# Half-row weight quantisation on 128 partitions, and early maxima inside the first projection

### What is the reference?

```python
x = x + attn_a(layernorm(x))      # 16 heads of 16, causal softmax, T = 1024, D = 256
x = x + ffn(layernorm(x))         # fp4_linear(silu(fp4_linear(x, w_gate)) * fp4_linear(x, w_up), w_down)
x = x + attn_b(layernorm(x))      # rotary; local window of 128 and every 64th key
x = x + ffn(layernorm(x))         # the same weights again

def fp4_quant_dequant(x):         # of x and of w, along the last dimension, blocks of 16
    scale = maximum(max(abs(xb), axis=-1) / 6.0, 1e-12)
    return GRID[searchsorted(MID, abs(xb / scale))] * sign(xb) * scale
```

### What does the change do?

w_gate and w_up are viewed as 1408 half-rows of 128 and laid on 128 partitions in 11 groups (1408 columns) where they lay as 704 rows on 88 partitions in 8 groups (2048 columns). Their transposes become 11 of 128x128 for each matrix in 3 turns, and the copy out of PSUM takes the two halves of a row apart. The maxima of the first 512 queries of the first head group (11 units), their turning and the cutting of their rows are issued inside projection A. The tiles of projection A get other places in SBUF, the values of its second half other PSUM banks, the stores of the last two chunks go to ScalarE's queue, two of four memsets go between the parts, and the first row loads go ahead of the loads of the second head group. The costs in the plan are changed, so that the order of attention A is planned anew.

```diff
-WROWS = 88
+HALF_ROWS = F * DC // P
+WCOLS = F * DC
 class Weights:
-        self.sources = {"g": (w_gate, 8), "u": (w_up, 8), "d": (w_down, 2)}
-        self.rows = {"g": WROWS, "u": WROWS, "d": P}
-        self.cols = {"g": 8 * D, "u": 8 * D, "d": 2 * F}
+        halves = [w.rearrange("r (c k) -> (r c) k", c=DC) for w in (w_gate, w_up)]
+        self.sources = {"g": (halves[0], HALF_ROWS), "u": (halves[1], HALF_ROWS), "d": (w_down, 2)}
...
-            for c in range(DC):
-                for i in (0, 4):
-                    self.turns.append((k, [j * D + c * P for j in range(i, i + 4)], P,
-                                       out[:, c, i * WROWS:(i + 4) * WROWS]))
+            for i in range(0, HALF_ROWS, 4):
+                starts = [j * P for j in range(i, min(i + 4, HALF_ROWS))]
+                self.turns.append((k, starts, P, out[:, :, i * P // DC:(i + len(starts)) * P // DC]))
...
     def copy_turned(self, dve, i, banks):
+        if k != "d":
+            src = src.rearrange("p (x c) -> p c x", c=DC)
 def project_first_stage(...):
-    ps_v = bank[:, 0:2, :].rearrange("p b (a n) -> p (b a) n", a=2)
+    ps_v = [bank[:, b:b + 2, :].rearrange("p b (a n) -> p (b a) n", a=2) for b in (0, 4)]
     def sync(sp):
         for u in range(NU):
-            for i, e in enumerate(FIRST_CHUNKS):
...
+            for i, j in ((0, 0), (0, 1), (1, 0), (0, 2), (1, 1), (1, 2)):
+                load(u, i, j)
+            for i in range(2):
+                store(sp, u, i)
     def last_parts(pool, two_ones):
         for u in range(NU):
+            if u == 1:
+                pool.wait_ge(s["part2_ready"], NCH)
+                two_ones(2)
     def vector(dve, maximum, rows):
-        for u in range(NU):
-            for i in range(NCH):
-                cut(u, i)
-            add_bias(u)
+        for i in range(NCH):
+            cut(0, i)
+        add_bias(0)
+        maximum(0)
+        cut(1, 0)
+        maximum(1)
+        cut(1, 1)
+        maximum(2)
+        maximum(3)
+        cut(1, 2)
+        maximum(4)
+        maximum(5)
+        cut(1, 3)
+        for i in range(6, EARLY_UNITS):
+            maximum(i)
+        rows()
+        add_bias(1)
     def scalar(act):
+        for u in range(NU):
+            for i in (2, 3):
+                store(act, u, i)
     def tensor(pe, maximum, turn_maxima):
-        scores(1)
-        values(1)
+        scores(1, 0)
+        maximum(0)
+        scores(1, 1)
+        maximum(1)
+        maximum(2)
+        scores(1, 2)
+        maximum(3)
+        maximum(4)
+        scores(1, 3)
+        maximum(5)
+        maximum(6)
+        values(1, 0)
+        maximum(7)
+        maximum(8)
+        values(1, 1)
+        for i in range(9, EARLY_UNITS):
+            maximum(i)
+        turn_maxima()
+        values(1, 2)
+        values(1, 3)
 def dense_tasks():
-            put("sp qk", "qk", c, 3600 if n else 2000 * c, -2)
-        for i, (heads, q, k0, kw, _) in enumerate(MAX_UNITS):
+            put("sp qk", "qk", c, (0, 4800, 3600, 3600)[n], -2)
+        if n == 0:
+            put("sp rows", "rows", 0, 2500, 0)
+        for i, (heads, q, k0, kw, _) in list(enumerate(MAX_UNITS))[0 if n else EARLY_UNITS:]:
...
-        put("dve", "wscale", 0, 3400, 9.1, ("sp w", "w", n, 0), *tail)
+        put("dve", "wscale", 0, 2600, 9.1, ("sp w", "w", n, 0), *tail)
...
-        put("dve", "wup", 0, 2200, 9.4, ("act", "wmag", n, 0))
-        put("dve", "woff", 0, 2200, 9.5, ("dve", "wup", n, 0))
+        put("dve", "wup", 0, 1600, 9.4, ("act", "wmag", n, 0))
+        put("dve", "woff", 0, 1600, 9.5, ("dve", "wup", n, 0))
...
-N_TURNS = 2 * 4 + len(F_CHUNKS)
+N_TURNS = 2 * 3 + len(F_CHUNKS)
 def attend_stage(...):
     def sync(sp):
+        load_rows(sp, 0, 0)
         for n in range(1, NQ):
...
-                if n == 1 and dst is qs[n]:
-                    load_rows(sp, 0, 0)
```

More of the change, by code:

```diff
@@ L136, in __init__ @@
             room = Room(nc, f"{name}_{k}", slot, slot + 16 * 1024)
-            self.w[k], self.v2[k] = (room.take(nm, [self.rows[k], self.cols[k]], n=1)[0] for nm in ("w", "v2"))
-            self.amax[k], self.s22[k], self.rinv[k] = (x[0:self.rows[k], 0:self.cols[k] // BLK] for x in scales[k])
+            self.w[k], self.v2[k] = (room.take(nm, [P, WCOLS], n=1)[0] for nm in ("w", "v2"))
+            self.amax[k], self.s22[k], self.rinv[k] = scales[k]
         self.loaded = {k: core.sem(f"w_loaded_{k}") for k in W_KEYS}
@@ L156, in load @@
         sp.dma_start(self.w[k][:, :].rearrange("p (a k) -> p a k", a=parts),
-                     src.rearrange("(a p) k -> p a k", p=self.rows[k])).then_inc(self.loaded[k], 16)
+                     src.rearrange("(a p) k -> p a k", p=P)).then_inc(self.loaded[k], 16)
     def scale(self, dve, k):
@@ L174, in value @@
     def value(self, pool, k, i):
-        n = self.cols[k] // 4
+        n = WCOLS // 4
         w, v2 = self.w[k][:, i * n:(i + 1) * n], self.v2[k][:, i * n:(i + 1) * n]
@@ L211, in turn @@
         need(pe, self.copied, i - 1)
-        r = self.rows[k]
         for j, c0 in enumerate(starts):
-            ins = self.nc.tensor.transpose(self.bank[0:cw, banks[i % 2], j * r:(j + 1) * r], self.w[k][:, c0:c0 + cw],
-                                           self.ident[0:r, 0:r])
+            ins = self.nc.tensor.transpose(self.bank[0:cw, banks[i % 2], j * P:(j + 1) * P], self.w[k][:, c0:c0 + cw],
+                                           self.ident[:, :])
         ins.then_inc(self.turned, 1)
@@ L220, in copy_turned @@
         dve.wait_ge(self.turned, i + 1)
-        self.nc.vector.tensor_copy(dst, self.bank[0:cw, banks[i % 2], 0:len(starts) * self.rows[k]]
-                                   ).then_inc(self.copied, 1)
+        src = self.bank[0:cw, banks[i % 2], 0:len(starts) * P]
+        if k != "d":
+            src = src.rearrange("p (x c) -> p c x", c=DC)
+        self.nc.vector.tensor_copy(dst, src).then_inc(self.copied, 1)
 class InLine:
@@ L605, in project_first_stage @@
 def project_first_stage(nc, core, bank, name, x_sb, x_loaded, w_sb, w_qk_loaded, w_v_loaded, ident, ident_loaded,
-                        bias_col, bias_col_loaded, bias_v, bias_v_loaded, parts_dram, vq, qk_first, first_loaded, room):
+                        bias_col, bias_col_loaded, bias_v, bias_v_loaded, parts_dram, vq, qk_first, first_loaded,
+                          small_room, turned_room, room):
     A4, W, NCH, PAIR = 4, 4 * P, 4, 2
@@ L610, in project_first_stage @@
     NPAIR = NU * A4 // PAIR
[L611 to L614, removed]
+    rest = room.take("rest", [P, NCH, W])
+    part = room.take("part", [P, 3, NCH, W], BF16)
+    xT = turned_room.take("xT", [P, DC, A4, P])
+    sb = small_room.take
+    xn = sb("xn", [P, PAIR, D], n=NPAIR)
     st, mv = sb("st", [P, PAIR, 6], n=NPAIR), sb("mv", [P, PAIR, 2], n=NPAIR)
@@ L626, in project_first_stage, with store, load @@
     parts_v = parts_dram.rearrange("j u (e p) t -> e u p j t", p=P)
-    def sync(sp):
-        for u in range(NU):
-            for i, e in enumerate(FIRST_CHUNKS):
[L631 to L642, removed]
+    def store(eng, u, i):
+        e = FIRST_CHUNKS[i]
+        lo = HQ * DH if e % 2 == 0 else 0
+        eng.wait_ge(s["part2_ready"], u * NCH + i + 1)
+        eng.dma_start(parts_v[e, u, lo:P], part[u][lo:P, :, e, :]).then_inc(stored[i // 2][u], 16)
+    def sync(sp):
+        def load(u, i, j):
+            e, terms = FIRST_CHUNKS[i], (Q_TERMS, K_TERMS)[i]
+            sp.wait_ge(s[f"part{j}_ready"], u * NCH + i + 1)
+            for r in range(TERMS):
+                if terms[r] == j:
+                    sp.dma_start(qk_first[:, i][term_rows(r), u, :],
+                                 part[u][0:HQ * DH, j, e, :]).then_inc(first_loaded[u], 16)
+        for u in range(NU):
+            for i, j in ((0, 0), (0, 1), (1, 0), (0, 2), (1, 1), (1, 2)):
+                load(u, i, j)
+            for i in range(2):
+                store(sp, u, i)
     def gpsimd(pool):
@@ L649, in gpsimd, with last_parts @@
             nc.gpsimd.tensor_tensor(rstd[m][:, :], var[m][:, :], half[:, :], ALU.pow).then_inc(s["rstd_ready"], 1)
-    def last_parts(pool):
+    def last_parts(pool, two_ones):
         for u in range(NU):
+            if u == 1:
+                pool.wait_ge(s["part2_ready"], NCH)
+                two_ones(2)
             for i, e in enumerate(FIRST_CHUNKS):
@@ L656, in last_parts, with vector @@
                                         ALU.subtract).then_inc(s["part2_ready"], 1)
-    def vector(dve):
+    def vector(dve, maximum, rows):
         def stats(m):
@@ L676, in cut @@
             dve.wait_ge(s["part0_ready"], u * NCH + i + 1)
-            nc.vector.scalar_tensor_tensor(rest[u][:, e, :], ps_qk[:, e, :], bias_col[:, e:e + 1],
+            nc.vector.scalar_tensor_tensor(rest[u][:, e, :], ps_qk[:, i, :], bias_col[:, e:e + 1],
                                            part[u][:, 0, e, :], ALU.add, ALU.subtract).then_inc(s["rest_ready"], 1)
@@ L683, in add_bias @@
```

(166 more changed lines are left out.)

5 lines of the change are left out of this document (1 added, 4 removed).

### What does the profiler show before the change?

The page is one execution under the profiler, slowest core; times in us unless marked ns, Lnnn a source line. Parts: engine busy times, 40 slices in busy tenths (PEclk is TensorE's granted clock), DMA queues, the critical chain, the costliest instruction groups (busy, mean ns, idle before and its releaser), DMA issues.

```text
span 491.5 us, 8803 instructions; the slowest of 8 cores (485.6 to 491.5 us)
## 1 busy us (share of the span) xinstructions
PE 434.2 (88%) x3296; PEld 255.7 (52%) x3296; DVE 367.2 (75%) x754; ACT 228.6 (47%) x441; POOL 179.8 (37%) x227
## 2 busy tenths in 40 slices
PE   1998889999799798888999996599999977889997
PEld 1552323443323354556777745376664444567775
DVE  4349697899989857699988797646874174899882
ACT  3640415678467477235335355135547733334331
POOL 1771200215834615144323366005445741343221
PEclk9996788999979889999999999679999998999999
DMA  7356623020200300500000056666000000000001
GB/s 175 116 156 186 172 79 92 2 61 2 60 2 1 96 30 0 155 0 1 0 3 0 0 155 201 174 173 162 6 5 3 1 0 2 1 0 13 22 12 43
DMA packets 22072, 29.07 MB, mean 59 GB/s; under 512 B 5246, under 2 KB 18686, under 8 KB 21326
## 3 DMA queue, kind: packets, MB, share of 16 engines
q1 hardware_dynamic: 16296, 23.46, 17.2%
q10 hardware_dynamic: 5734, 5.05, 3.7%
HBM read 20.14 MB, written 6.59 MB: 54 GB/s over the span
## 4 chain that ended last, share of the span: by engine, by line
PE 68%; DVE 12%; issue 6%; SPq 4%; DMA 3%; ACT 3%; POOL 3%; ACTq 0%; POOLq 0%; DVEq 0%
PE bank L1188 19%; PE bank L2051 14%; PE bank L1671 13%; PE bank L2125 7%; DVE aA_nmax L1126 4%; PE bank L764 3%; PE bank L2080 3%; PE bank L2110 2%; PE bank L2064 1%; SPq L639 1%; SPq L297 1%; PE bank L560 1%; DMA x_sb<-x 1%; PE bank L1744 1%; SPq L1091 1%
## 5 line engine op out<-in xcount | busy, mean ns | idle before, releaser
L1167 ACT ACTIVATE aA_prob<-bank 128x512 f32<-128x512 f32 (+1 forms) x152 | 77.0, 582 | 62.1 <-PE bank L1188 61.5
L1188 PE MATMUL bank<-qk_qk 99*128 99x512 bf16 (+7 forms) x384 | 96.5, 362 | 10.3 <-DVE aA_nmax L1126 3.7
L1126 DVE TENSOR_REDUCE aA_nmax<-bank 128x1 f32<-128x512 f32 (+3 forms) x152 | 90.3, 652 | 12.0 <-PE bank L1188 11.6
L1188 PEld LDWEIGHTS bank<-qk_qk 96*128 96x128 bf16 (+1 forms) x384 | 35.0, 102 | 71.7 <-DVE aA_nmax L1126 32.5
L1107 POOL TENSOR_SCALAR_AFFINE_SELECT aA_prob<-aA_prob 128x512 f32<-128x512 f32 x32 | 26.1, 827 | 77.3 <-ACT aA_prob L1167 77.3
L1671 PE MATMUL bank<-qk_qk 96*32 96x160 bf16 (+7 forms) x784 | 44.6, 254 | 0.5 <-ACT aB_prob L1629 0.2
L1188 PE MATMUL bank<-aA_prob,vq 128*32 128x512 f32 (+3 forms) x384 | 41.8, 511 | 1.8 <-POOL aA_prob L1107 1.8
L1629 ACT ACTIVATE aB_prob<-bank 128x512 f32<-128x512 f32 (+1 forms) x64 | 33.2, 574 | 17.4 <-PE bank L1671 17.0
L1671 PEld LDWEIGHTS bank<-qk_qk 96*32 96x32 bf16 (+3 forms) x784 | 27.0, 107 | 19.4 <-issue 8.7
L1513 POOL TENSOR_SCALAR_AFFINE_SELECT aB_prob<-aB_prob 128x512 f32<-128x512 f32 x32 | 20.4, 637 | 38.5 <-ACT aB_prob L1629 38.5
L1533 DVE TENSOR_REDUCE aB_nnear<-bank 128x3 f32<-128x480 f32 (+1 forms) x44 | 25.9, 636 | 8.1 <-PE bank L1671 8.0
(11 more groups left out here) (217 smaller groups left out, 864.3 us busy)
## 6 DMA issues: line engine op xcount, KB each, us to landing
qk_qk<-parts_A SPq DMA_DIRECT2D x36, 128.0 KB, 2.9
qk_qk<-parts_B SPq DMA_DIRECT2D x36, 128.0 KB, 2.9
parts_B<-pB_part ACTq DMA_DIRECT2D x10, 256.0 KB, 3.2
qk_qk<-pA_part SPq DMA_DIRECT2D x24, 64.0 KB, 2.0
parts_A<-pA_part SPq DMA_DIRECT2D x4, 384.0 KB, 3.8
pB_tab<-rope_d SPq DMA_DIRECT2D x1, 1536.0 KB, 8.4
qk_qk<-parts_B SPq DMA_DIRECT2D x24, 64.0 KB, 3.0
x_sb<-x SPq DMA_DIRECT2D x4, 256.0 KB, 6.4
```

The costliest lines, as they stand in the source:

```text
L1126: nc.vector.tensor_reduce(dst, src, AX.X, ALU.max, negate=True).then_inc(s["m_taken"], 1)
L1167: nc.scalar.activation(dst, src, ACT.Exp, scale=SCALE).then_inc(s["e_taken"], 1)
L1188: return nc.tensor.matmul(out, lhsT, rhs, start=start, stop=True, skip_group_check=True)
```

### What were the times without the change?

| what | before |
|---|---|
| median of 3 runs | 494.35 us (493.57 to 520.32) |
| profiled execution: time / span of its slowest core | 493.3 / 491.5 us |
| spans of the 8 cores | 485.6 to 491.5 us |
| mean granted TensorE clock, die 0 / die 1 | 0.946 / 0.946 |
| TensorE (PE) busy | 434.2 us, 88% of the span |
| VectorE (DVE) busy | 367.2 us, 75% |
| ScalarE (ACT) busy | 228.6 us, 47% |
| GpSimd (POOL) busy | 179.8 us, 37% |
| chain that ended last, by engine | PE 68%, DVE 12%, issue 6%, SP queue 4%, DMA 3% |

### What was expected?

The prediction took a chain from DMA issuing to VectorE to TensorE to bound the kernel where the change acts. From 494.35 us it took 6 us for the early maxima and 2 for the weights: 486.0 us, range 480.0 to 493.0.

### Did it help?

Run time went down by 2.4%.

| what | before | after |
|---|---|---|
| median of 4 runs | 493.96 us | 481.54 us (480.92 to 482.60) |
| ratio of the two | | 0.9755, 95% interval 0.9728 to 0.9781 |
| profiled execution: time / span of its slowest core | 493.3 / 491.5 us | 481.9 / 480.2 us |
| PE / DVE / ACT / POOL busy, us | 434.2 / 367.2 / 228.6 / 179.8 | 430.6 / 360.5 / 227.7 / 169.8 |
| mean granted clock, die 0 / die 1 | 0.946 / 0.946 | 0.952 / 0.956 |

The kernel became 2.45% faster, some 12 us. Some executions were disturbed and took 2% longer or more; the ratios here, and the single times quoted from the experiments, are those of undisturbed ones.

A forecast was written before the change was run, and what follows sets the result against it.

The forecast's parts named there:

- Exponent units 7 us earlier: Start of attention after the first projection: moved maxima and earlier row loads let exponent units begin about 7 us earlier.
- a few us: First projection: TensorE's work for the moved maxima lands in an already full stretch, so the projection ends a few us later.
- Six of the 7 us reach the end: From exponent units to kernel end: about 6 us of the gain stays, since later stretches are held by TensorE.
- The weights count 2 us: Quantisation of w_gate and w_up: six shorter VectorE operations save some 4 us; partly off the path, 2 us counted.
- The other side: First projection: in-order TensorE stalls at maxima before Q and K land, delaying matmuls, stores and loads; ends near 498 us.

### Why the time was forecast right and its parts were not

The forecast was 486.0 us in a range of 480 to 493; 481.5 us came. The direction and the range held. Of its two terms, 6 us from the early maxima and 2 us from the weights, each was wrong by a factor of two or more, in opposite ways, so that the number came as near as it did partly by luck. The main cause of the outcome is the half-row quantisation of w_gate and w_up with the order planned for it: alone it gives a ratio of 0.9786 (0.9745 to 0.9826), of 0.9755 for the whole change. The early maxima alone give 0.9945.

**Exponent units 7 us earlier.** These units take the scores less the row maxima, which VectorE first cuts into rows to be loaded beside Q. They began 5.0 us earlier (their first products on TensorE stand at 46.83 us after 51.79). The forecast took the six loads and a stored part off the path, which happened, but the row cutting that had been done at 46 us now ended at 42.9, held by a longer projection on TensorE: the eleven maxima on TensorE push its last products back, so that VectorE adds the last bias at 43.38 us where it did so at 35.84. The forecast had put this later end at "a few us" and had not subtracted it.

**Six of the 7 us reach the end.** This is the step that failed for the early maxima: about 2 us did (with the early maxima alone the third of VectorE's four folds, each of which joins the two parts of the maxima of a head group, came at 122.6 us of the span instead of 124.6, and the kernel took 490.9 to 494.8 us, a ratio of 0.9945, 0.990 to 0.999). What comes next is set by the maxima of the second half of the queries, on VectorE. VectorE before, and then after (start us, duration us, line, tile): the first line of each is the last of the projection, the second the first maxima of the second half. After, the maxima and rows of the first half are done by then; before, its maxima stand between the two lines, and its rows were cut from 44.83 us on.

```profile
35.84 1.23 DVE L682 TENSOR_TENSOR vq<-bank,b_v 128x1024 f32<-128x1024 f32 x1 [1.98 <-PE bank L773]
...
43.62 1.29 DVE L1126 TENSOR_REDUCE aA_nmax<-bank 128x1 f32<-128x512 f32 x2 [0.41 <-PE bank L1188]
```

```profile
43.38 1.23 DVE L693 TENSOR_TENSOR vq<-bank,b_v 128x1024 f32<-128x1024 f32 x1 [0.52 <-PE bank L802]
44.53 3.07 DVE L1180 TENSOR_REDUCE aA_nmax<-bank 128x1 f32<-128x512 f32 x5
```

They start 0.9 us later than before, and the first fold, which ends them, stands at 64.23 us after 64.97 on the slowest cores. The exponent units of the first half were 5 us early, and the fold was 0.7 us early.

**The weights count 2 us.** This is the mis-sized term. The forecast put VectorE's saving at some 4 us, 0.7 us for each of six passes (it went by one pass of 2.7 us and one of 1.6, which differ by 1.1, but five of the six passes took 2.3 to 2.5 us, so that 0.7 was near); the three long passes and the reciprocals took 8.2 and 8.0 us for w_gate and w_up and take 5.5 and 5.8 now, 4.8 us less. It then let half of it count, as lying off the path. It lay on it: VectorE was busy 27.85 of 30 us from 135 to 165 us, with the maxima, one cutting of rows and the quantisation of w_up to do, and maxima and rows that TensorE needs stand behind the passes. Here is VectorE of the kernel before, where the rows wait behind the second rounding pass of w_gate (start us, duration us):

```profile
126.59 0.18 DVE L1132 TENSOR_TENSOR aA_nmax<-aA_nmax,aA_nmax 128x16 f32<-128x16 f32 x1
126.69 0.69 DVE L1126 TENSOR_REDUCE aA_nmax<-bank 128x4 f32<-128x512 f32 x1
127.29 2.28 DVE L195 SCALAR_TENSOR_TENSOR w_g_v<-w_g_w,w_g_v 88x2048 f32<-88x2048 f32 x1
129.49 0.27 DVE L1141 CAST aA_rows<-bank 16x128 bf16<-16x128 f32 x1
129.79 0.28 DVE L1143 TENSOR_TENSOR aA_left<-bank,aA_rows 16x128 f32<-16x128 f32 x1
130.10 1.65 DVE L1145 CAST aA_rows<-aA_left 16x128 bf16<-16x128 f32 x1
```

The next score products of TensorE waited for VectorE until 133.07 us. After the change the pass is over before the fold, and the rows are cut from 126.47 us on:

```profile
121.77 1.61 DVE L194 SCALAR_TENSOR_TENSOR w_g_v<-w_g_w,w_g_v 128x1408 f32<-128x1408 f32 x1
...
126.47 0.27 DVE L1189 CAST aA_rows<-bank 16x128 bf16<-16x128 f32 x1
126.78 0.28 DVE L1191 TENSOR_TENSOR aA_left<-bank,aA_rows 16x128 f32<-16x128 f32 x1
127.09 0.21 DVE L1193 CAST aA_rows<-aA_left 16x128 bf16<-16x128 f32 x1
```

The second cast took 1.65 us before, beside instructions of GpSimd, and 0.21 us here. GpSimd had a part in TensorE's waits as well. From 115 to 135 us TensorE waited as long for clearings of the diagonal on GpSimd as for VectorE (what waited, for what: us, times, longest us); the two clearings took 2.7 us each, beside the two rounding passes of w_gate, and 0.64 us when alone:

```profile
PE bank L1188 <- POOL aA_prob L1107: 1.8, 2, 1.0
PE bank L1188 <- DVE aA_nmax L1126: 1.8, 1, 1.8
```

With the new layout alone, in the old order, the kernel took 487.6 us (before: 493.9 to 497.2 on the same chip); with VectorE brought back to its old length on these passes and some 1.3 us beyond it, by instructions whose results nobody uses, it took 492.5 to 493.2 (before: 492.9 to 497.1 on the chip of this run). There TensorE of the slowest core waited 2.2 us for VectorE from 115 to 135 us and not at all for GpSimd, so the time came back without those waits. VectorE's passes carry a good part of the layout's gain: of the 6.7 us by which the feed-forward began earlier with the layout (189.8 against 196.5 us), at most about 3.9 went with them (193.7). The rest is left to the shorter passes on GpSimd and ScalarE and the fewer transposes; none of these was tried by itself, and their shares stay open. The new costs in the plan, on the old layout, gave a ratio of 0.9946 (0.9894 to 0.9999). Layout and order together bring the start of the feed-forward 9 to 10 us forward, more than the two apart (6.7 and 1.2), but that surplus is near the scatter between executions and stays open.

**The clock.** No term of the forecast stood for it in these stretches. Before, TensorE was 7.24 of 10 us busy at 125 to 135 us, and the granted clock was 0.75 at 130 to 140 and 0.70 at 170 to 180 us, that is, half or more of these stretches at 1.2 GHz; after, it was busy 9.86 of 10 and stayed at 1.00. From 135 to 165 us the clock was 0.89 and from 165 to 185 us 0.83, now 1.00 in both: 30 x 0.11 + 20 x 0.17 = 6.7 us of full-clock time no longer lost on the slowest cores (an estimate; the mean of the eight cores from 115 to 185 us is 6.2 us before and 0 after). The Trainium skill, "TensorE: Matmul & The Clock Gate", section "HAM oscillation — how this bites in real kernels", says that waits between batches of matmuls (there for DMA) let the clock fall back to half; the order of waits and falls here agrees, with 0.75 behind the waits of 115 to 135 us and 1.00 where they were gone. After the change, TensorE stood 3.2 us in short waits from 135 to 165 us, and no fall followed. The clock of these stretches does not make the gain by itself: with the new costs in the plan alone the same mean was down to 0.7 us, and the kernel still took 492.6 to 493.8 us; with VectorE's passes made long again it was 2.2 us, at 492.5 to 493.2 us. How the 12 us divide between the clock and the waits was not separated further.

**The other side.** The forecast's way to a slower kernel, TensorE standing at the first maxima before Q and K had landed, did not happen: after the change TensorE was busy 10.00 of 10 us from 20 to 30 and again from 30 to 40 us. Its granted clock did fall there, to 0.94 and 0.81, but on the four cores of one die only: the other four, and all eight with the early maxima alone, had 1.00 in both stretches, so the longer projection by itself does not explain it, and the cause stays open.

### What carries over to other kernels?

Before counting work that is moved to the front, look for what the next stage waits for last: here the exponent units came 5 us earlier and only 2 us of it stayed, because the other half of the maxima began no earlier. A background task that shares an engine with the critical stream, in one list that runs in order, can cost most of its length where that engine has few gaps: here 6.4 us more on VectorE cost some 5 us of the kernel's time. Read its price from the engine's busy share in that stretch (27.85 of 30 us here), not from the whole span (75%). A layout that fills all 128 partitions shortens every pass of such a task at once.

### What did the runs show of the hardware?

The passes over the weights cost by their columns: 2.26 to 2.71 us for 2048 columns on 88 partitions, 1.60 to 1.89 us for 1408 on 128, a ratio of 0.71 at the short end where the columns have 0.69.

Not expected: long passes of VectorE with two SBUF operands and GpSimd's instructions were longer where they ran side by side. In the kernel before, the clearing of the diagonal (L1107) took 0.64 us alone and 2.66 us when it began beside the 2.28 us rounding pass at 127.29 us, so that it ended 0.5 us after that pass:

```profile
118.64 0.64 POOL L1107 TENSOR_SCALAR_AFFINE_SELECT aA_prob<-aA_prob 128x512 f32<-128x512 f32 x1 [0.89 <-ACT aA_prob L1167]
...
127.40 2.66 POOL L1107 TENSOR_SCALAR_AFFINE_SELECT aA_prob<-aA_prob 128x512 f32<-128x512 f32 x1 [2.15 <-ACT aA_prob L1167]
```

Over the attention its mean fell from 827 to 647 ns (32 of them). The Trainium skill, "SBUF — State Buffer", section "SBUF: two separate sides", says that VectorE with two SBUF inputs and GpSimd, where it reads SBUF as here, take a shared port pair in turn, each for a whole instruction; the trace agrees for this one, 0.64 us against 2.66. It is not what carried the time: with the layout alone its mean was 761 ns and the kernel took 487.6 us; with VectorE's passes made long again its mean was 672 ns, and the kernel was back at 492.5 us.
